# Attention steps in two halves of two heads, and some work moved between steps

## The edit

The scores of heads 0 and 1 wait only for the exponentials of heads 0 and 1 of the step before, those of heads 2 and 3 for the rest, and each half signals by itself. Each half has its own two maxima (four reductions in a step, where there were two), and its exponentials wait only for them. Beside that, some work changes its place: the second half of the query norms comes one step later, the refinement of the reciprocal root for the last layer norm (x2_rstd) comes after the step's key norms, the additions of the output bias on POOL come in other steps, and one product of expert 0 comes at the end of step 30 and not after step 31.

```diff
+BIAS_STEPS = (2, 6, 10, 11, 14, 15, 18, 19)
 def scores(n):
-                if n:
-                    pe.wait_ge(exp_done, 8 * n)
                 for r in range(R):
+                    if n and r % 2 == 0:
+                        pe.wait_ge(exp_done, 8 * (n - 1) + 2 * r + 4)
                     rows = slice(HD * r, HD * r + HD)
                     mm = pe.matmul(ps[0:S, r, 0:KEYS], QF[rows, g, b * S:(b + 1) * S], KR[b % 3][rows, g, :],
                                    start=True, stop=True)
-                mm.then_inc(score_mm, 1)
+                    if r % 2:
+                        mm.then_inc(score_mm, 1)
...
                 dense(STEPS[n][1])
+                if n == N - 2:
+                    first_product(0, 0, 1, False)
...
-            first_product(0, 0, 1, False)
             pv(N - 1)
...
 def keys_out(b, c):
-                        act.wait_ge(score_mm, 4 * (b - 2))
+                        act.wait_ge(score_mm, 8 * (b - 2))
...
 def exps(n, r0, r1):
-                act.wait_ge(max_done, 2 * n + 2)
                 for r in range(r0, r1):
+                    act.wait_ge(max_done, 4 * n + 2 * (r // 2) + 2)
...
 def maxima(n):
                 g = n % G
-                dve.wait_ge(score_mm, n + 1)
-                for kind, (k0, k1) in enumerate(((0, IMG), (IMGP, KEYS))):
-                    dve.tensor_reduce(nmax[:, g, :, kind], ps[0:S, 0:R, k0:k1], AX.X, ALU.max, negate=True).then_inc(max_done, 1)
+                for h in range(2):
+                    dve.wait_ge(score_mm, 2 * n + h + 1)
+                    r = slice(2 * h, 2 * h + 2)
+                    for kind, (k0, k1) in enumerate(((0, IMG), (IMGP, KEYS))):
+                        dve.tensor_reduce(nmax[:, g, r, kind], ps[0:S, r, k0:k1], AX.X, ALU.max, negate=True).then_inc(max_done, 1)
...
 VectorE's attend(n):
                 if m >= 1:
                     x2_sums(m - 1)
-                    x2_rstd(m - 1)
...
-                if n - QSTEP - 2 in range(C):
-                    q_norm(1, n - QSTEP - 2)
+                if n - QSTEP - 3 in range(C):
+                    q_norm(1, n - QSTEP - 3)
...
                         key_norm(b + 1, g)
+                if m >= 1:
+                    x2_rstd(m - 1)
...
 POOL's attend(n):
-                if n % 3 == 2 and n < N - 8:
-                    if n == 2:
+                if n in BIAS_STEPS:
+                    if n == BIAS_STEPS[0]:
                         pool.wait_ge(d_ob, 16)
-                    add_bias(n // 3)
+                    add_bias(BIAS_STEPS.index(n))
```

## The program it belongs to

```python
x = x + self_attention(layernorm(x))
q = rms_norm(linear(layernorm(x), q_w, q_b), norm_q_w)
k, v         = rms_norm(linear(ctx_txt, k_w, k_b), norm_k_w),             linear(ctx_txt, v_w, v_b)
k_img, v_img = rms_norm(linear(ctx_img, k_img_w, k_img_b), norm_k_img_w), linear(ctx_img, v_img_w, v_img_b)
out = attention(q, k_img, v_img) + attention(q, k, v)      # softmax(q k / sqrt(32)) v, each
x = x + linear(out, o_w, o_b)
x = x + sum_e weights[e] * ((silu(h @ Wg[e]) * (h @ Wu[e])) @ Wd[e])      # h = layernorm(x)
```

## Baseline

| what | us |
|---|---|
| median of 3 runs (779.83 to 783.87) | 781.29 |
| profiled execution, its own time | 778.82 |
| its span | 776.8 |
| TensorE (PE) busy | 745.3 (96%) |
| VectorE (DVE) busy | 491.8 (63%) |
| ScalarE (ACT) busy | 382.1 (49%) |
| GpSimd (POOL) busy | 497.1 (64%) |

### Its profile

One profiled execution on the slowest core, in us unless ns is written; L12 is line 12 of the kernel. 1 busy time (PEld: TensorE's weight loads), 2 busy tenths in 40 slices (PEclk: granted clock), 3 DMA queues, 4 the chain that ended last, 5 costly groups with the idle time before them and its releaser, 6 DMA issues.

```text
span 776.8 us, 12344 instructions
## 1 busy us (share of the span) xinstructions
PE 745.3 (96%) x4631; PEld 627.3 (81%) x4631; DVE 491.8 (63%) x724; ACT 382.1 (49%) x960; POOL 497.1 (64%) x408
## 2 busy tenths in 40 slices
PE   5999999999999889899999999999999999999998
PEld 4779777777777666688889889898898898898986
DVE  3678565777766688648845736647449357366463
ACT  4533668777778688736323333423334143334220
POOL 2764267786886857708398865956947758659500
PEclk9999999999999999999999999999999999999999
DMA  9721011011010111052011112131021111111102
GB/s 286 274 95 42 1 41 42 2 42 42 2 42 2 55 56 56 1 163 96 1 54 55 55 55 67 42 109 55 6 104 55 55 54 55 55 56 53 55 1 95
DMA packets 21532, 48.09 MB, mean 62 GB/s; under 512 B 2033, under 2 KB 3569, under 8 KB 20961
## 3 DMA queue, kind: packets, MB, share of 16 engines
q1 hardware_dynamic: 21472, 47.31, 18.3%
HBM read 43.61 MB, written 1.84 MB: 59 GB/s over the span
## 4 chain that ended last, share of the span: by engine, by line
PE 75%; DVE 11%; ACT 6%; issue 3%; DMA 2%; POOL 1%; SPq 0%; DVEq 0%; ACTq 0%; POOLq 0%
PE ps L305 23%; PE ps L307 22%; PE ps L306 22%; ACT prob L977 5%; PE ps L610 2%; PE ps L626 2%; DVE tmp L1573 2%; DMA X<-in_x 2%; DVE blk L1578 2%; DVE nmax L1393 1%; PE ps L642 1%; DVE h_lo L1218 1%; DVE u L1573 1%; POOL prob L1796 1%; DVE stats L1230 1%
## 5 line engine op out<-in xcount | busy, mean ns | idle before, releaser
L1796 POOL TENSOR_TENSOR prob<-prob,prec 112x1028 f32<-112x1028 f32 x64 | 94.2, 1494 | 38.9 <-DVE prec L1398 38.1
L977 ACT ACTIVATE prob<-ps,nmax 112x257 f32<-112x257 f32 (+1 forms) x256 | 102.9, 428 | 32.8 <-DVE nmax L1393 32.8
L1895 POOL TENSOR_TENSOR w_res<-w_raw,w_hi 128x512 fp32r<-128x512 f32 x56 | 90.8, 1633 | 31.8 <-ACT w_hi L838 31.2
L305 PE MATMUL ps<-ed_hi,h_hi 128*128 128x512 f32 x224 | 88.0, 393 | 1.1 <-DVE h_lo L1218 0.6
L1589 DVE SCALAR_TENSOR_TENSOR acc<-ps,wtok,acc 128x512 f32<-128x512 f32 x56 | 41.7, 748 | 72.7 <-PE ps L307 72.7
L306 PE MATMUL ps<-ed_lo,h_hi 128*128 128x512 f32 x224 | 87.3, 390 | 0.0
L307 PE MATMUL ps<-ed_hi,h_lo 128*128 128x512 f32 x224 | 87.2, 389 | 0.0
L306 PE MATMUL ps<-t_lo,w_hi 128*128 128x448 f32 x224 | 82.0, 366 | 0.0
L305 PE MATMUL ps<-t_hi,w_hi 128*128 128x448 f32 x224 | 81.9, 366 | 0.0
L1807 POOL TENSOR_TENSOR ed_lo<-ed_raw,ed_hi 128x512 fp32r<-128x512 f32 x32 | 40.9, 1311 | 54.3 <-ACT ed_hi L838 54.3
L1168 ACT ACTIVATE blk<-blk 128x896 f32<-128x896 f32 x28 | 26.7, 954 | 90.7 <-DVE blk L1573 90.7
(11 more groups left out here) (286 smaller groups left out, 2037.8 us busy)
## 6 DMA issues: line engine op xcount, KB each, us to landing
ed_raw<-in_wd SPq DMA_DIRECT2D x8, 1024.0 KB, 5.5
w_raw<-in_wg SPq DMA_DIRECT2D x7, 1024.0 KB, 5.5
w_raw<-in_wu SPq DMA_DIRECT2D x7, 1024.0 KB, 5.5
ctx_raw<-in_ctxT SPq DMA_DIRECT2D x8, 768.0 KB, 4.5
txt_raw<-in_ctx_txt SPq DMA_DIRECT2D x2, 944.0 KB, 6.6
X<-in_x SPq DMA_DIRECT2D x1, 1792.0 KB, 14.7
out<-acc SPq DMA_DIRECT2D x7, 256.0 KB, 2.0
wk_raw<-in_wkT SPq DMA_DIRECT2D x2, 512.0 KB, 5.3
```

What stands on the lines that cost most here:

```text
L305: pe.matmul(o, wh, xh, start=first, stop=False)
L977: act.activation(prob[g][:, r, k0:k1], ps[0:S, r, k0:k1], ACT.Exp, bias=nmax[:, g, r, kind:kind + 1], accum_out=psums[:, g, r, kind:kind + ...
L1796: pool.tensor_tensor(p, p, prec[:, g, :, kind:kind + 1].to_broadcast([S, R, k1 - k0]), ALU.mult)\
L1895: pool.tensor_tensor(results[u][i], sources[u][i], f(w_hi[u][i][:]), ALU.subtract).then_inc(w_lo_done[u], 1)
```

## Timing with the edit

Change in run time: -0.77%.

The change made the kernel faster: 773.06 us (median of 7 runs, 771.84 to 777.51) against 780.99 us before, measured beside it (median of 7 runs). The ratio is 0.9923, with a 95% interval of 0.9902 to 0.9944; of 780.99 us that is 6.0 us. The profiled execution took 773.06 us, with a span of 771.0 us against 776.8 us, 5.8 us less.

The account below looks back on a forecast made before the run. The prediction took TensorE as the bound, busy 745.3 of 776.8 us, with gains only from its 31.5 us idle. Terms 4 + 1 + 1 + 1 = 7 us gave about 774.5 us, range 768 to 781.5 us.

Parts of the forecast that it names:

- the four terms: Gains forecast for TensorE's waits: score loop 4 us, query norms and root 1, bias additions 1, moved product 1.
- The loop would give 4 of the 6.6 us of waits: Attention steps: halving takes 4 of the 6.6 us, in 16 waits, that scores wait for the previous step's exponentials.
- Two heads' scores go out inside the wait, and exponentials start earlier: Score loop: reasons for the 4 us; exponentials of heads 0 and 1 start after half of the maxima.
- half of the score work is behind it: Score loop: the last exponential still gates the second half, but half of the score work is already done.
- Added reductions would cost VectorE 0.1 us each, mostly in idle time: VectorE: 64 more reductions at 0.1 us fixed cost each, 6 to 7 us in all, mostly inside idle time.
- Query norms later and the root's refinement behind the key norms: TensorE's waits for kx and KR: these two moves take about 1 us of 3.0 us.
- Bias additions elsewhere: TensorE's wait for POOL's prob: additions moved off the steps before the projection take 1 of 1.7 us.
- The product ahead of the last step: Last step: fills the 2.2 us wait for xn, leaves the last transposes' copy uncovered; about 1 us net.
- The last steps are capped: Last attention steps: the gain is limited because ScalarE itself is busy 19.11 of 20 us.
- The way to the other side: VectorE's added 6 to 7 us delay key norms, reciprocals and copies; TensorE waits, near 785 us; chance of slower 0.09.

## Looking back

### Why the prediction was right, and where its terms were off

The forecast was 774.5 us, a gain of about 7 us; 773.06 us was measured, a gain of 6.0 us by the ratio of 0.9923 and of 7.9 us by the medians. The direction and the size held, the size in part by luck: one of the four terms gave nothing, one gave nearly twice its forecast, and one reason given for the largest was wrong. The main cause is the halving of the loop of scores, maxima and exponentials, and the second is the place of one small VectorE chain, the refinement of the reciprocal root. With the halving alone the kernel took 775.98 us (0.9956 of before, 3.45 us saved up to the last scores), with the moves alone 776.42 us (0.9961, 2.31 us saved in an execution that lost about 0.8 us to a fallen clock); the whole change saved 5.69 us there. In the last four steps the two overlap: 1.69 and 1.79 us alone, 2.56 us together.

- **The loop would give 4 of the 6.6 us of waits: nearly right in size, wrong in the place.** It gave 3.45 us. But 4.3 us live on: the second half of the scores waits while the first half runs, and the scores of a step take up to 1.32 us in place of 0.90. The gain comes from the first four steps (0.97 us) and the last four (1.69 us); the 23 steps between give 0.8 us.
- **Two heads' scores go out inside the wait, and exponentials start earlier.** The second of these carries most. With the first half of the scores held back until all exponentials were done, 0.78 of the 0.97 us and 1.51 of the 1.69 us remained, and the kernel took 776.81 us against 775.98. That "half of the score work is behind it" was wrong: the heads' matmuls run side by side, so that two heads take 0.89 us and four 0.90 us, and the half behind the last exponential is no shorter than the whole.
- **What stopped the loop from giving more.** ScalarE's wait for maxima fell from 32.8 to 13.5 us, but ScalarE then waits 18.2 us (3.4 before) for the value products whose copies stand between its exponentials. With the copies of value and key products put one head's exponentials later the kernel took 769.47 us (0.9857 of before), and the scores were back to 0.90 us in all steps but one. The forecast did not follow ScalarE's list past the wait that it removed.
- **Added reductions would cost VectorE 0.1 us each, mostly in idle time.** They cost 0.064 us of busy time each (57.0 to 61.1 us for 64 more), and no wait of TensorE for VectorE in the attention steps grew with the whole change. Reductions in a row overlap: their single durations add up to 59.7 us before and 68.9 us after, more than the busy time, and so a further one costs less than durations suggest. The Trainium skill, "VectorE: DVE Perf Modes", section "The TRN2 errata", gives a VectorE operation on PSUM 120 cycles beside one for each element. By it, as an estimate, a whole reduction takes 906 ns on average and a half one 516 ns; the traces show 933 and 538 ns, so it agrees with the durations within 4%.
- **Query norms later and the root's refinement behind the key norms: 1 us of the 3.0 us for kx and KR.** Too small. The refinement alone, moved, saved 1.8 us in the last four steps: VectorE had stood 1.41 us for ScalarE's root ahead of the key norms, and with them the maxima of the next step were late too. The query norms gave some tenths at most: the longest wait for kx is 1.46 to 1.51 us in the four kernels that leave them in place and 0.89 to 1.32 us in the four that move them; their move was not tried by itself.
- **Bias additions elsewhere: 1 of 1.7 us of the wait for POOL.** Right: 1.2 us came in steps 21 to 27 wherever the moves were in, and none where only the halving or the refinement was. Of the moves only the additions lie there; they were not tried by themselves, so this rests on what is left over.
- **The product ahead of the last step: 1 us.** Wrong, nothing. It covered the two waits of the last step (0.86 and 1.47 us) and left one of 2.68 us ahead of the next product with the values. At full clock the stretch from the last scores to the last output projection took 26.85 us with the product moved and 26.86 us with it back.
- **The last steps are capped, as ScalarE is busy 19.11 of 20 us.** Wrong: they gained most, 2.56 us in four steps. The share left out what the steps were waiting for. The first of the four, with the wait of 1.47 us for KR, became 1.54 us shorter, and that took both parts of the change: with the refinement moved alone 0.93 us of wait for exponentials stood there in its place, with the halving alone 0.69 us of the wait for KR remained. The last two steps became shorter by 0.57 and 0.45 us, about as much as ScalarE, busy as it was, still waited for maxima in each (0.45 and 0.35 us).
- **The way to the other side, VectorE's added work delaying keys and copies,** did not come about. VectorE's busy time rose by 4.7 us over the span, and the span fell by 5.8 us all the same.

### What to carry to other kernels

In a loop over several engines, follow the list of the engine that is freed up to its next wait: a wait removed there comes back at the next semaphore if that one hangs on the engine you want to feed, and moving copies by one place was worth about 3 us here (2.6 by the medians, 3.8 by the starts of the steps), nearly as much as the 3.45 us of the halving. Keep a wait for another engine's tiny result behind work that is ready, as with the root ahead of the key norms. When a group of matmuls is split by a wait, look at its duration too, since the wait of one half is hidden behind the work of the other. And where matmuls run side by side, sending half of them ahead does not shorten the other half.

### What the runs showed of the hardware

Score matmuls of 32 rows run side by side: those of four heads start within 0.02 us of one another and take 0.90 us together, those of two heads take 0.89 us.

TensorE's clock falls after some waits of 1.2 to 2.7 us and not after others of the same length. The wait of 1.50 us for kx near 190 us stands in the kernel before with a granted clock of 1.00, and in three other profiled executions waits of 1.21, 1.49 and 1.51 us stand there with 0.79 to 0.81 over the 8 us around them; first the kernel before, then that with only x2_rstd moved (columns as above):

```profile
188.00:196.00 8.00, 6.19 (x72) 5.09 (x71) 7.59 (x15) 5.55 (x22) 4.90 (x6) 1.00 0.30 100
```

```profile
188.00:196.00 8.00, 6.10 (x58) 4.97 (x57) 6.65 (x12) 4.39 (x17) 4.56 (x5) 0.81 0.32 101
```

The same goes for the wait of 2.7 us in the last step: behind it the clock fell to 0.71 over 4 us in the whole change and stayed at 1.00 with the copies later. In windows of 2 us the clock goes down to 0.50 in these falls. Such a fall costs about 0.7 to 1.2 us near 190 us (0.75, 1.16 and 1.06 us lost against before between the scores of step 14 and those of step 15), and about 1.2 us at the end of the attention steps (28.06 against 26.86 us). A matmul of 448 columns takes 0.57 us in place of 0.36 us while it lasts. The Trainium skill, "TensorE: Matmul & The Clock Gate", Part 1, says that the clock has two levels, 1.2 and 2.4 GHz, that the lower is the default and that activity lifts it; by that the lower one held during these falls, and the 0.50 and the longer matmuls after a wait agree. A span of one execution is therefore good to no more than 1 or 2 us in this kernel, and the starts of the steps told the kernels apart where the spans did not.
